# Three attention stages: where in a turn the maxima of the next turn are computed, sent and loaded for

**Profiler page.** The page is one execution under the profiler, slowest core; times in us unless marked ns, Lnnn a source line. Parts: engine busy times, 40 slices in busy tenths (PEclk is TensorE's granted clock), DMA queues, the critical chain, the costliest instruction groups (busy, mean ns, idle before and its releaser), DMA issues. The chain is left out here.

```text
span 7094.9 us, 213811 instructions
## 1 busy us (share of the span) xinstructions
PE 6087.0 (86%) x80192; PEld 3598.2 (51%) x80192; DVE 5451.4 (77%) x9914; ACT 4048.9 (57%) x8862; POOL 2458.7 (35%) x1545
## 2 busy tenths in 40 slices
PE   6888688988888888888898889679999678888898
PEld 3333355655555665555565566434444333334555
DVE  6565699999999999999999999875555565554444
ACT  3444477777777777777777777563443334443221
POOL 1000266666666666666666666400000100000000
PEclk8888799999999999999999999889999878888999
DMA  2000122222222222222222222142222110000000
GB/s 70 27 27 27 35 62 56 59 71 59 57 68 62 58 58 72 58 59 69 60 60 63 67 58 61 33 160 72 54 71 55 44 49 26 28 27 28 1 0 12
DMA packets 326501, 370.09 MB, mean 52 GB/s; under 512 B 80208, under 2 KB 219600, under 8 KB 325584
## 3 DMA queue, kind: packets, MB, share of 16 engines
q1 hardware_dynamic: 325584, 357.87, 19.7%
HBM read 115.64 MB, written 39.85 MB: 22 GB/s over the span
## 5 line engine op out<-in xcount | busy, mean ns | idle before, releaser
L1588 POOL TENSOR_TENSOR rot_local<-raw_local,tab_local 128x512 f32<-128x512 f32 x768 | 1288.0, 1701 | 110.7 <-ACT raw_local L1790 96.7
L1629 PE MATMUL pA_local<-wqkv_local,xsT_local 128*128 128x512 f32 x2304 | 1196.0, 615 | 60.8 <-issue 34.4
L1596 POOL TENSOR_TENSOR qk_local<-qk_local,inv_local 128x1024 f32<-128x1024 f32 x384 | 733.9, 1911 | 1089.9 <-DVE inv_local L1952 892.4
L1913 DVE TENSOR_TENSOR qk_local<-raw_local,tab_local 128x512 f32<-128x512 f32 x768 | 1036.6, 1369 | 4.1 <-ACT raw_local L1790 4.1
L1830 ACT ACTIVATE pr_local<-pS_local,mx_local 128x64 f32<-128x64 f32 x3072 | 650.4, 368 | 69.2 <-DVE mx_local L1964 69.1
L1790 ACT ACTIVATE raw_local<-pA_local 128x512 f32<-128x512 f32 x768 | 461.1, 646 | 367.2 <-PE pA_local L1629 352.1
L1958 DVE TENSOR_TENSOR qk_local<-qk_local,rot_local 128x1024 f32<-128x1024 f32 x384 | 657.0, 1711 | 5.9
L832 DVE TENSOR_REDUCE peaks_low_rank<-ring_low_rank 128x1 f32<-128x512 f32 (+3 forms) x608 | 399.8, 663 | 324.4 <-PE ring_low_rank L717 209.1
L920 ACT ACTIVATE prob_low_rank<-s_low_rank 128x1024 f32<-128x1024 f32 (+3 forms) x384 | 311.0, 811 | 485.4 <-PE s_low_rank L770 267.1
L832 DVE TENSOR_REDUCE peaks_rope<-ring_rope 128x1 f32<-128x512 f32 (+3 forms) x608 | 376.5, 659 | 259.5 <-PE ring_rope L717 213.0
L832 DVE TENSOR_REDUCE peaks_mha<-ring_mha 128x1 f32<-128x512 f32 (+3 forms) x608 | 376.6, 659 | 259.2 <-PE ring_mha L717 212.5
(11 more groups left out here) (404 smaller groups left out, 12532.1 us busy)
## 6 DMA issues: line engine op xcount, KB each, us to landing
v_local<-vt_local SPq DMA_DIRECT2D x3072, 64.0 KB
scratch_low<-split_low_rank SPq DMA_DIRECT2D x64, 384.0 KB, 2.6
k_low_rank<-scratch_low SPq DMA_DIRECT2D x128, 128.0 KB
q_low_rank<-scratch_low SPq DMA_DIRECT2D x32, 384.0 KB
k_mha<-scratch_mha SPq DMA_DIRECT2D x96, 96.0 KB
wqkv_local<-in_local_wqkv SPq DMA_DIRECT2D x36, 256.0 KB, 3.4
k_rope<-scratch_mha SPq DMA_DIRECT2D x96, 96.0 KB
q_low_rank<-scratch_low SPq DMA_DIRECT2D x32, 256.0 KB
```

Of the source, the lines that this page charges most:

```text
L1588: ins_ = pool.tensor_tensor(ro[:, :, m * half:(m + 1) * half], rw[:, :, (1 - m) * half:(2 - m) * half], sine, ALU.mult)
L1596: pool.tensor_tensor(part, part, inv[:, m, :].unsqueeze(2).broadcast_to([P, H, DH]), ALU.mult).then_inc(scaled[m].sem, 1)
L1629: pe.matmul(bank_of(now, "p", j)[:], xsT[a.s % 4][:, 0:P], wqkv[:, j * CW:(j + 1) * CW], start=True, stop=True) \
L1913: dve.tensor_tensor(qk[a.s % 2][:, j, :].rearrange("p (h d) -> p h d", d=DH), raw[:, j, :].rearrange("p (h d) -> p h d", d=DH), table, ALU ...
```

**Starting point.**

| what | value |
|---|---|
| time, median of 3 runs | 7089.53 us (7087.12 to 7101.81) |
| the profiled execution: time, span | 7096.55 us, 7094.9 us |
| PE, DVE, ACT, POOL busy, share of the span | 86%, 77%, 57%, 35% |
| maxima pieces on DVE (L832), each attention | 608, 659 to 663 ns each, 376.5 to 399.8 us in all |
| exponentials on ACT (L920), each attention | 384, 811 or 812 ns each, 306.5 to 311.0 us in all |
| starts of the first load issue of consecutive turns, mha | 364.73, 408.10, 452.11, 494.54 us |
| granted TensorE clock, mha 400 to 600 us | 0.85 of full speed |
| granted TensorE clock, low_rank 5000 to 5200 us | 0.98 of full speed |

**Computes.**

```python
scores = jnp.einsum('bhqk,bhsk->bhqs', q, k) / jnp.sqrt(jnp.float32(dk))
scores = jnp.where(causal_mask, jnp.float32(-1000000000.0), scores)
weights = jax.nn.softmax(scores, axis=-1)
ctx = jnp.einsum('bhqs,bhsk->bhqk', weights, v)
```

**Patch.** Before, the next turn's near pieces are computed in steps 7 to 12 and its far pieces from step 13 into steps 2 and 3 of the turn they belong to; near maxima are transposed at step 14, far maxima at step 5 of their own turn. After it, the near pieces run in steps 2 to 7 of the turn before, the far pieces in steps 9 to 24 (two in each step to 19, then one); near maxima are transposed at step 9, far maxima ahead of step 2 of their own turn. The loads of a turn's near half wait for step 15 of the turn two back, which used the same buffers, in place of the last step of that turn; those of the far half wait as before. The order of DMAs in SP's program is the same.

```diff
-    TAIL = 4
-    OUT1, TURN1, OUT0, TURN0 = 4, 5, 12, 14
-    tail_at = {2: (FAR - TAIL, FAR - TAIL + 2), 3: (FAR - TAIL + 2, FAR)}
-    near_at = {s: (2 * (s - 7), min(2 * (s - 7) + 2, NEAR)) for s in range(7, 13)}
-    far_at = {13: (0, 1), 14: (1, 2)}
-    far_at.update({s: (2 * (s - 14), min(2 * (s - 14) + 2, FAR - TAIL)) for s in range(15, NS + 2)})
+    OUT1, NEG0, TURN0, OUT0, FAR0, NEG1 = 4, 8, 9, 12, 9, NS
+    near_at = {s: range(2 * (s - 2), min(2 * (s - 2) + 2, NEAR)) for s in range(2, 8)}
+    far_at, j = {}, 0
+    for s in range(FAR0, NS + 1):
+        m = 2 if FAR - j > NS + 1 - s else 1
+        far_at[s] = range(j, j + m)
+        j += m
...
             def load(n, w):
-                if not (isinstance(n, int) and n <= 1):
-                    sp.wait_ge(s_ready.sem, s_ready.at(n - 1, 0))
                 for half, here in ((0, near_in[w]), (1, far_in[w])):
+                    if not (isinstance(n, int) and n <= 1):
+                        sp.wait_ge(s_ready.sem, s_ready.at(n - 1, 0) if half else s_ready.at(n - 2, 4 * CH))
...
             def peak_rows(n, w, idx, half):
                 if half:
-                    sp.wait_ge(taken.sem, taken.at(n, FAR_PEAKS + 1))
+                    sp.wait_ge(taken.sem, taken.at(n, LEAD + 1 if isinstance(n, int) and n == 0 else LEAD))
...
             def body(n, w, idx, first, more):      # TensorE
                 place = begin(first)
+                turn_peaks(n, place, n, 1)
                 for s in range(2, NS + 2):
...
-                    if s == TURN1:
-                        turn_peaks(n, place, n, 1)
+                    if s == TURN0 and more:
+                        turn_peaks(n, place, n + 1, 0)
                     if s == OUT0:
                         turn_out(n, place, n, 0)
-                    if s == TURN0 and more:
-                        turn_peaks(n, place, n + 1, 0)
...
             def body(n, w, idx, first, more):      # VectorE
+                copy_peaks(n, place, n, w, idx, 1)
...
-                    if s == 3:
-                        negate(n, place, n, 1)
-                    if s == TURN1:
-                        copy_peaks(n, place, n, w, idx, 1)
-                    if s == OUT0:
-                        if more:
-                            negate(n, place, n + 1, 0)
-                        normalize(n, place, n, 0)
+                    if s == NEG0 and more:
+                        negate(n, place, n + 1, 0)
                     if s == TURN0 and more:
                         copy_peaks(n, place, n + 1, w1, idx1, 0)
+                    if s == OUT0:
+                        normalize(n, place, n, 0)
+                    if s == NEG1 and more:
+                        negate(n, place, n + 1, 1)
```

More of the change, by code:

```diff
@@ L549, in attend @@
     LAST0 = 2 * CH - 1
-    OUT1, TURN1, OUT0, TURN0 = 4, 5, 12, 14
-    tail_at = {2: (FAR - TAIL, FAR - TAIL + 2), 3: (FAR - TAIL + 2, FAR)}
-    near_at = {s: (2 * (s - 7), min(2 * (s - 7) + 2, NEAR)) for s in range(7, 13)}
-    far_at = {13: (0, 1), 14: (1, 2)}
-    far_at.update({s: (2 * (s - 14), min(2 * (s - 14) + 2, FAR - TAIL)) for s in range(15, NS + 2)})
-    assert near_at[12][1] == NEAR and far_at[NS + 1][1] == FAR - TAIL
-    LEAD, PER = NEAR + 1 + FAR - TAIL, NEAR + FAR + 4
-    FAR_PEAKS, NEAR_PEAKS = LEAD + TAIL, LEAD + TAIL + 1 + NEAR + 3
+    OUT1, NEG0, TURN0, OUT0, FAR0, NEG1 = 4, 8, 9, 12, 9, NS
[5 more added lines that the diff above has]
+        j += m
+    assert j == FAR
+    LEAD, PER = NEAR + 1 + FAR, NEAR + FAR + 4
+    NEAR_PEAKS = LEAD + NEAR + 1 + len(far_at[FAR0])
     RING = 3
@@ L747, in ahead @@
                 turn_peaks(0, place, 0, 0)
-                for j in range(FAR - TAIL):
+                for j in range(FAR):
                     far_piece(0, place, 0, 0, j)
@@ L793, in body @@
                 place = begin(first)
+                turn_peaks(n, place, n, 1)
                 for s in range(2, NS + 2):
                     def between(j, s=s):
[L796 to L801, removed]
+                        if more and j < len(near_at.get(s, ())):
+                            near_piece(n, place, w1, idx1, near_at[s][j])
+                        if more and j < len(far_at.get(s, ())):
+                            far_piece(n, place, w1, idx1, far_at[s][j])
                     if s < NS:
@@ L850, in copy_peaks @@
                 at, src = place.next()
-                assert at % PER == (FAR_PEAKS if half else NEAR if isinstance(turn_, int) and turn_ == 0 else NEAR_PEAKS) % PER
+                first = isinstance(turn_, int) and turn_ == 0
+                assert at % PER == ((LEAD if first else LEAD - 1) if half else NEAR if first else NEAR_PEAKS) % PER
                 dve.wait_ge(filled.sem, filled.at(n, at + 1))
@@ L873, in ahead @@
                 copy_peaks(0, place, 0, 0, 0, 0)
-                for j in range(FAR - TAIL):
+                for j in range(FAR):
                     piece(0, place, *far[j])
+                negate(0, place, 0, 1)
             def body(n, w, idx, first, more):
@@ L879, in body @@
                 place = begin(first)
+                copy_peaks(n, place, n, w, idx, 1)
                 for s in range(2, NS + 2):
[L881 to L887, removed]
-                    if s == 3:
-                        negate(n, place, n, 1)
+                    for j in near_at.get(s, ()) if more else ():
+                        piece(n, place, *near[j])
+                    for j in far_at.get(s, ()) if more else ():
+                        piece(n, place, *far[j])
                     if s == OUT1 and not first:
                         normalize(n, place, n - 1, 1)
-                    if s == TURN1:
-                        copy_peaks(n, place, n, w, idx, 1)
-                    if s == OUT0:
-                        if more:
-                            negate(n, place, n + 1, 0)
-                        normalize(n, place, n, 0)
+                    if s == NEG0 and more:
+                        negate(n, place, n + 1, 0)
                     if s == TURN0 and more:
                         copy_peaks(n, place, n + 1, w1, idx1, 0)
+                    if s == OUT0:
+                        normalize(n, place, n, 0)
+                    if s == NEG1 and more:
+                        negate(n, place, n + 1, 1)
                 if not more:
```

**After the run.** New time over old: 0.9455, so faster.

| | before | after |
|---|---|---|
| time, median of 4 runs each | 7091.58 us (7087.12 to 7101.81) | 6706.25 us (6701.92 to 6712.01) |
| ratio | | 0.9455, 95% interval 0.9439 to 0.9472 |
| span of the profiled execution | 7094.9 us | 6710.3 us |
| mha: first score to last output | 107.5 to 788.3, 680.8 us | 109.2 to 619.2, 510.0 us |
| low_rank: the same | 4802.7 to 5580.4, 777.7 us | 4628.6 to 5365.7, 737.1 us |

The kernel is 385 us faster. The three attentions alone give 170.8 + 40.6 + 171.5 = 382.9 us of it. From the first load issue of one turn of mha to the next there were 42.4 to 45.8 us, 44.1 in the mean of thirteen turns; now there are 32.0 to 32.1.

A forecast was written before the change was run, and what follows sets the result against it. TensorE was taken to set the pace in mha and rope. Gains of 170 and 25 us of wait and 128 us of clock, less 10 us for fuller steps, made about 313 us: 6,777 us, range 6,700 to 6,890.

The forecast's parts named there:

- The rows are late because sixteen load issues stand ahead of them in SP's program: mha and rope, step 8: SP begins sixteen loads at 408.10 and reaches the far peak rows only at 422.23.
- The rows would land ahead of step 8: Far peak rows, behind eight far loads, go out near 415.2 and land at 417.7, before step 8 at 418.9.
- The wait's price: TensorE's wait at step 8 goes: 5.3 us x 16 turns x 2 stages = 170 us, and 25 us in low_rank.
- The lost clock: TensorE in mha and rope: about 13 us a turn at half speed, 4 us a turn won back, 128 us.
- Fuller early steps: Steps 2 to 7 gain pieces and become bound by VectorE, later steps lose them; a cost of 10 us.
- The strongest way to the other side: Far rows still late at step 8, four light steps 0.35 us longer each, 45 us: about 7,135 us; chance of slower 0.03.

**Why the prediction was right in its mechanism and small in its sum.**

The main cause of the gain: TensorE no longer stands at step 8 of each turn (the first score product of the far half of the queries) waiting for the far peak rows (the maxima to be subtracted, sent by two small DMAs), 192.8 us in the three attentions (82.5, 27.6 and 82.7), and no longer works at half clock behind that stop, which shows as 183.6 us less busy time for the same 80192 matmuls. Together 376.4 of the 384.6 us by which the span shrank. The early loads of the near half do most of it alone: put into the old kernel by themselves they gave 6764 us, 329 of the 385 us.

- *The rows are late because sixteen load issues stand ahead of them in SP's program.* Shown. With the eight near loads moved into the turn before, and nothing else, the waits fell from 192.8 to 38.4 us. With eight idle loads put ahead of the rows in the changed kernel, stops of 4.7 us came back, and the kernel took 6962 us, though the rows themselves took 1.7 us from issue to landing in the median in mha, as before. With the near loads alone moved, SP had issued the far loads by 315.23 and then issued nothing until 317.70, just behind the copy of the maxima, which ended at 317.66. The Trainium skill, "DMA: Bandwidth & Descriptors", section "Anatomy of one DMA — SWDGE (gpsimd) path", says that a DMA's wait on a semaphore is served on the sequencer that issues it, before dispatch. SP's pause until 317.70 agrees with that, on another issuing engine than the section's.
- *The rows would land ahead of step 8.* So they did: in the turn read they were issued at 373.9, and step 8 began at 378.3 without a wait.
- *The wait's price, 170 us in mha and rope and 25 in low_rank.* Measured 165.2 and 27.6 us.
- *The lost clock, 4 us a turn, 128 us.* This is the term that was too small. Its own reading, about 13 us at half speed a turn, is 6.5 us of loss; it was cut to 4 because VectorE's reductions were to press at full clock. The trace shows 12.4 us of work at half clock and 6.2 us of loss in a turn of mha, all of it won back: with the change TensorE was busy 4.00 of 4.00 us in the middle of a turn, and VectorE 3.5 to 3.6 of 4, just fast enough. In all it was 183.6 us, of which about 11 in low_rank, where no clock had been counted. The Trainium skill, "TensorE: Matmul & The Clock Gate", section "HAM oscillation — how this bites in real kernels", prices a throttled stretch at its length times (1 − 1.2/2.4); on these 12.4 us that is an estimate of 6.2 us, and the measured busy time of a turn, 37.8 against 31.6 us, agrees.
- *Fuller early steps cost 10 us.* Over a whole turn they cost nothing that shows. The first eight steps of the turns read did grow, from 10.8 us (408.10 to 418.9) to 11.3 (367.01 to 378.31), but waits and busy time account for 376.4 of the 384.6 us of span, and the 8 us left are a gain and no cost. The longer waits for the negated maxima in mha and rope (3.0 us before, 14.0 after) are balanced by shorter ones for the exponentials there (17.2 before, 2.8 after).
- *The strongest way to the other side: rows still behind the loads, and 45 us of longer steps.* It did not come about; no row gave the 0.35 us a step behind its price. The half of it that exists is another: with the pieces moved but the near loads put back to their old wait, TensorE stopped at step 2 for 5.8 us in the turn read, and the kernel took 7067.5 us, with mha and rope 47 and 45 us shorter than before and low_rank 68 us longer.

The sum was 6,777 us and the measurement 6,706, near the low end of 6,700 to 6,890; the clock term accounts for 56 of the 71 us between them, and the 10 us of cost that did not show for most of the rest. The turn of about 43.6 us that it was worked out with was 44.1 us in the mean of mha, which changes little.

**What to carry to other kernels.**

When a small, urgent DMA shares its issuing engine with bulk loads, count the issues ahead of it in program order: here sixteen at 0.8 to 0.9 us each, 14 us, in mha and rope stood ahead of rows that each took 1.7 us from issue to landing. Issue the loads as soon as their buffers are free, half by half, so that the urgent one finds the queue short. And price a stop of TensorE with the stretch behind it: look at the granted clock and at the busy time for an unchanged number of matmuls, since in this kernel a stop of 5.9 us cost 12.1.

**What the runs showed of the hardware that was not expected.**

Stops of like length were followed by different amounts of work at half clock: 12.4 us behind a stop of 5.9 us in the kernel before, about 9 us behind one of 4.6 us with eight idle loads, about 7 us behind one of 5.8 us with the pieces moved alone. With four idle loads, stops of 1.2 to 1.3 us left the clock at 1.00 in most turns and at 0.50 for some microseconds in every fourth. What decides this was not tried. Where the near loads alone were moved, with stops of 0.9 us on average, the mean clock of mha was 1.00.
